# Late expert tiles: per-matrix weight loads and routed rows three tiles ahead

### What is the reference?

```python
x = x + _L0_attn_a_ref(_layernorm(x), ...)     # 16 heads of 16, causal
x = x + _L0_ffn_ref(_layernorm(x), ...)
x = x + _L0_attn_b_ref(_layernorm(x), ...)     # state h, 16 numbers per feature:
                                               #   h = dA_t * h + dBx_t;  y_t = sum_n h * C_t
x = x + _L0_ffn_ref(_layernorm(x), ...)

# _L0_ffn_ref: 8 experts, the best 2 per token
top_vals, top_idx = jax.lax.top_k(x @ router_w, 2)
importance = softmax(top_vals)
gate = silu(einsum('th,ehf->etf', x, w1))      # w1, w3: 256 x 512 per expert
up = einsum('th,ehf->etf', x, w3)
expert_out = einsum('etf,efh->eth', gate * up, w2)
```

### What was edited?

The load of a late tile is taken apart. Each of its three matrices has its own semaphore and is asked for when the last reader of the same buffer, two tiles earlier, is done: the gate product for the first, the upper product for the second, the lower product for the third. TensorE waits for each matrix where it reads it. The routed rows have four buffers in place of three, and are asked for three tiles ahead, behind the turn and GpSimd's reading of the tile four earlier. The instructions of TensorE, VectorE, ScalarE and GpSimd keep their order.

```diff
-        NX, NY = 3, 4
+        NX, NY = 4, 4
...
-        t_weights = [sem(f"t_weights{i}") for i in range(2)]
+        t_gate_in, t_raise_in, t_lower_in = ([sem(f"t_{name}_in{i}") for i in range(2)] for name in ("gate", "raise", "lower"))
...
-            def load_tile(i):
+            def load_weights(i, k, free, landed):
+
                 if i >= 2:
-                    sp.wait_ge(t_out, i - 1)
+                    sp.wait_ge(free, i - 1)
                 e = sp.value_load(ffn.tile_expert[0:1, EARLY + i:EARLY + i + 1], min_val=0, max_val=E - 1)
-                for w, w_dram in zip(tw[i % 2], ffn.weights):
-                    sp.dma_start(w[:, :, :], w_dram[bass.ds(e, 1)].rearrange("a (c p) f -> p (a c) f", p=P)).then_inc(t_weights[i % 2], 16)
+                sp.dma_start(tw[i % 2][k][:, :, :],
+                             ffn.weights[k][bass.ds(e, 1)].rearrange("a (c p) f -> p (a c) f", p=P)).then_inc(landed[i % 2], 16)
+
+            def load_first(i):
+                load_weights(i, 0, t_gate, t_gate_in)
+                load_weights(i, 1, t_up, t_raise_in)
+
+            def load_rows(i):
                 if i >= NX:
                     sp.wait_ge(t_turned, i - NX + 1)
                     sp.wait_ge(t_read, i - NX + 1)
...
+            for i in range(NX - 1):
+                load_rows(i)
+            load_first(0)
             for i in range(LATE):
-                load_tile(i)
+                if i + 1 < LATE:
+                    load_first(i + 1)
+                load_weights(i, 2, t_out, t_lower_in)
+                if i + NX - 1 < LATE:
+                    load_rows(i + NX - 1)
...
             def gate(i):
-                pe.wait_ge(t_weights[i % 2], 48 * (i // 2 + 1))
+                pe.wait_ge(t_gate_in[i % 2], 16 * (i // 2 + 1))
...
             def raise_(i):
...
+                pe.wait_ge(t_raise_in[i % 2], 16 * (i // 2 + 1))
...
             def lower(i):
                 pe.wait_ge(t_hT, i + 1)
+                pe.wait_ge(t_lower_in[i % 2], 16 * (i // 2 + 1))
```

### What does the profiler show before the change?

The page is one execution under the profiler, slowest core; times in us unless marked ns, Lnnn a source line. Parts: engine busy times, 40 slices in busy tenths (PEclk is TensorE's granted clock), DMA queues, the critical chain, the costliest instruction groups (busy, mean ns, idle before and its releaser), DMA issues. The chain is left out here.

```text
span 2876.1 us, 28372 instructions
## 1 busy us (share of the span) xinstructions
PE 2068.4 (72%) x8482; PEld 1133.9 (39%) x8483; DVE 1295.4 (45%) x2436; ACT 961.6 (33%) x1743; POOL 692.8 (24%) x837
## 2 busy tenths in 40 slices
PE   3788888888849965655655656646667863999998
PEld 1344444444425632322322322323333321566665
DVE  4555554555232224443433443433559994222222
ACT  1244334343412225433413423423425530222222
POOL 0001110111113422311321321321323422344443
PEclk9699999999969987877768778867878985999999
DMA  5521443134045230223223213213210002622221
GB/s 156 93 52 39 90 90 75 42 63 90 24 136 144 46 90 26 77 77 92 77 65 93 77 65 94 76 64 92 72 54 6 17 23 98 175 45 45 45 44 29
DMA packets 140824, 205.39 MB, mean 71 GB/s; under 512 B 16528, under 2 KB 101328, under 8 KB 137552
## 3 DMA queue, kind: packets, MB, share of 16 engines
q1 hardware_dynamic: 108848, 155.79, 19.3%
q0 software_dynamic: 31872, 48.30, 8.3%
HBM read 144.17 MB, written 61.55 MB: 72 GB/s over the span
## 5 line engine op out<-in xcount | busy, mean ns | idle before, releaser
L1945 DVE TENSOR_TENSOR ma_hC<-ma_hs,ma_bC 128x1024 f32<-128x1024 f32 x128 | 156.0, 1219 | 510.8 <-issue 475.9
L2081 PE MATMUL ma_yp<-ma_hC,cf 128*128 128x512 f32 x512 | 306.9, 732 | 0.6 <-DVE ma_hC L1945 0.6
L1935 DVE TENSOR_TENSOR_SCAN ma_hs<-ma_dA,ma_dBx 128x1024 f32<-128x1024 f32 x128 | 300.4, 2347 | 0.0
L458 DVE TENSOR_REDUCE rowmax<-mx 128x1 f32<-128x384 f32 (+3 forms) x352 | 211.9, 638 | 149.6 <-PE mx L605 146.2
L386 ACT ACTIVATE probs<-sc 128x384 f32<-128x384 f32 (+1 forms) x384 | 184.0, 528 | 247.2 <-PE sc L636 245.4
L2089 PE MATMUL ma_tile_g<-cf,ma_txin 128*128 128x128 f32 x80 | 27.0, 440 | 331.0 <-DMA ma_txin<-expert_rows_f 331.0
L1324 DVE TENSOR_TENSOR f_hid<-f_gate,f_up_p 128x512 f32<-128x512 f32 x104 | 71.5, 688 | 400.9 <-PE f_up_p L1374 400.9
L1369 PE MATMUL f_gate_p<-f_w,f_exT 128*128 x416 | 200.2, 604 | 2.1 <-ACT f_exT L1288 1.3
L1392 PE MATMUL f_out_p<-f_w,f_hT 128*128 x832 | 199.2, 383 | 2.7 <-ACT f_hT L1296 1.5
L1374 PE MATMUL f_up_p<-f_w,f_exT 128*128 x416 | 195.8, 593 | 0.0
L603 PE MATMUL mx<-KS,QS 96*128 96x384 bf16 (+3 forms) x512 | 147.8, 335 | 66.3 <-DVE rowmax L458 58.7
(11 more groups left out here) (276 smaller groups left out, 3504.8 us busy)
## 6 DMA issues: line engine op xcount, KB each, us to landing
ma_tw<-in_w_dram SPq DMA_DIRECT2D x120, 512.0 KB, 4.6
f_w<-in_w_dram SPq DMA_DIRECT2D x48, 512.0 KB, 4.8
f_xin<-expert_rows_f POOLq DMA_DIRECT2D x104, 132.5 KB, 2.4
qk_parts<-parts SPq DMA_DIRECT2D x8, 1536.0 KB, 6.1
QS<-qk_parts SPq DMA_DIRECT2D x16, 384.0 KB, 8.6
KS<-qk_parts SPq DMA_DIRECT2D x16, 384.0 KB, 10.0
ma_txin<-expert_rows_f SPq DMA_DIRECT2D x40, 132.5 KB, 5.7
QS<-qk_parts SPq DMA_DIRECT2D x16, 256.0 KB, 10.7
```

Source lines behind the costliest of these rows:

```text
L458: nc.vector.tensor_reduce(rowmax[:, i, h:h + n], mx[u % 2][:, 0:n * (i + 1) * P].rearrange("p (h k) -> p h k", h=n), AX.X, ALU.max).then_i ...
L1935: nc.vector.tensor_tensor_scan(hs[n % 2][:, :, :].rearrange(flat), dA[n % AHEAD][:, :, :].rearrange(flat), dBx[n % 2][:, :, :].rearrange(f ...
L1945: nc.vector.tensor_tensor(hC[n % 2][:, :, :], hs[n % 2][:, :, :], both(bC), ALU.mult).then_inc(hC_ready, 1)
L2081: last = nc.tensor.matmul(yp[:, c, :], ident, hC[n % 2][:, c, :], start=n == 0, stop=n == NS - 1)
```

### What were the times without the change?

| What | Value |
|---|---|
| Time, median of 2 runs | 2881.26 us (2880.23 to 2882.29) |
| The profiled execution: time / span in the trace | 2877.9 us / 2876.1 us |
| Late tiles: first to last turn of routed rows, start | 1081.8 to 2099.1 us |
| Busy over the span: TensorE / VectorE / ScalarE / GpSimd | 72% / 45% / 33% / 24% |
| Busy from 1500 to 1600 us, same order | 59.21 / 36.88 / 36.26 / 17.03 us |
| Busy from 2200 to 2300 us (no late tiles), same order | 77.57 / 97.51 / 46.42 / 39.75 us |
| Routed rows of a late tile: issue to landing, median | 5.7 us |
| One weight matrix of a late tile: issue to landing, median | 4.6 us |

### What did the forecast say?

The prediction took TensorE to bound the late expert tiles, by a wait for routed rows. From 2881 us it took 331 for that wait and 60 for the clock, and added 45 given back: 2535 us, range 2475 to 2615 us.

### Did it help?

Run time went down by 14.3%.

| | Before | After |
|---|---|---|
| Time, median of 2 runs | 2881.26 us (2880.23 to 2882.29) | 2464.01 us (2463.68 to 2464.34) |
| Profiled execution: time / span | 2877.9 / 2876.1 us | 2464.34 / 2462.5 us |
| First to last turn of routed rows | 1081.8 to 2099.1 us | 1081.3 to 1689.7 us |
| One weight matrix, issue to landing, median | 4.6 us | 3.9 us |
| Routed rows, issue to landing, median | 5.7 us | 3.7 us |

The change takes 417 us away; the ratio of the times is 0.8568, with a 95% interval of 0.8523 to 0.8613.

A forecast was written before the change was run, and what follows sets the result against it.

The forecast's parts named there:

- The wait lies on the path and goes as a whole: Late expert tiles: nearly all 331.0 us of TensorE's idle time before the turn of the routed rows would go.
- The weights must come earlier as well: Late tiles' loads: rows three tiles ahead, each weight four half-steps before reading; about 8.3 us off 25.8 us a pair.
- The gain from the clock: TensorE in late tiles: fewer slow products behind waits, 1 to 2 us a pair, 40 to 80 us in all.
- Time given back: Late tiles: waits of GpSimd and ScalarE come out more at the quicker pace, costing 30 to 50 us.
- SyncE's queue as the next limit: In-order loads held up by GpSimd every tile, gate waiting for weights: time near 2880 us; chance of within 2%: 0.03.

### Why the direction was right and the size too small

The main cause: before, TensorE sat idle for 331.0 us before the turn of the routed rows, because their load was asked for only after the lower product that comes right before that turn, behind three weight loads. In the kernel before, SyncE waits for that product 38 times, and one such tile runs like this (start, duration; the lower product on TensorE, then SyncE's three weight loads and the rows; the turn starts at 1524.87 us):

```profile
SPq L1641 <- PE ma_tile_t L2119: 900.8, 38, 65.7
```

```profile
1512.74 1.89 PE L2119 MATMUL ma_tile_t<-ma_tw,ma_thT 128*128 128x256 f32 x8
```

```profile
1515.38 1.40 SPq L1643 DMA_DIRECT2D ma_tw<-in_w_dram  x3
1517.61 0.35 SPq L1648 DMA_DIRECT2D ma_txin<-expert_rows_f  x1
```

After the change that wait is zero. The idle time also lowered TensorE's clock, and 92.5 us more came from the same products at a higher clock. The prediction was 2535 us, with a range of 2475 to 2615 us; measured were 2464 us. Of the 71 us between them, 32.5 are a gain from the clock that was put too low, 30.4 are time given back that was put too high, and the other 8 lie outside the stretch and between executions.

- **The wait lies on the path and goes as a whole: right.** The prediction took off 331 us. In the stretch from the first to the last turn, no wait for rows or weights is left, and VectorE's idle time before its product with C falls from 510.8 to 131.2 us over the whole kernel. TensorE still sets the pace, as predicted: it is busy for 502.8 of the stretch's 608.4 us, VectorE for 436.6.
- **The weights must come earlier as well (the change moves both): shown.** With the rows alone asked for ahead, the kernel took 2706.5 us, and TensorE waited 169.7 us for weights instead. With the weights alone split, it took 2766.2 us, and 220.9 us of the wait for rows were left. The two halves alone save 171 and 111 us, 282 in sum, and together 417 us: each alone still leaves a wait in most tiles, and with it most or all of the slow clock.
- **The gain from the clock: mis-sized, 92.5 us where the prediction put 60.** It expected products behind a wait to get faster, by 1 to 2 us for each pair of states (one late tile); 92.5 / 40 is 2.3 us. The step that failed was the choice of row. The prediction read the cost of the slow clock from a gate product that took 3.62 us. That product was slow behind another wait, for scaled rows, as TensorE's timeline of the kernel before shows (start, duration, idle before and releaser):

```profile
1503.71 1.09 PE L2113 MATMUL ma_tile_t<-cf,ma_thid 128*128 128x128 f32 x4 [9.69 <-ACT ma_tyo L1838]
1504.59 3.62 PE L2096 MATMUL ma_tile_g<-ma_tw,ma_txT 128*128 128x512 f32 x4
```

  That wait is still there after the change, and gate products still take 672 ns on average (689 before). Behind the wait for rows stand other products: the turn itself, preparation of the next batch, the spread of C and the sum over states. In the tile whose rows came at 1524.87 us, they went like this in the kernel before:

```profile
1525.35 1.06 PE L2019 MATMUL ma_pp<-cf,ma_xh 128*128 128x128 f32 x4
1526.21 0.63 PE L2073 MATMUL ma_bC<-ma_bcs,ma_spread 96*128 96x512 bf16 x1
1526.63 3.23 PE L2081 MATMUL ma_yp<-ma_hC,cf 128*128 128x512 f32 x4
```

  From the start of the turn to the end of the sum over states this is 1529.86 - 1524.87 = 4.99 us. After the change the same four kinds of products take 2.76 us where no wait stands before them (1220.99 to 1223.75 us in its trace). So about 2.2 us were lost in this tile. The groups of four such products in the stretch, before (busy us, mean ns):

```profile
L2081 PE MATMUL ma_yp<-ma_hC,cf 128*128 128x512 f32 x308 | 189.7, 749 | 0.0
...
L2073 PE MATMUL ma_bC<-ma_bcs,ma_spread 96*128 96x512 bf16 x78 | 38.9, 499 | 0.0
...
L2089 PE MATMUL ma_tile_g<-cf,ma_txin 128*128 128x128 f32 x79 | 26.8, 440 | 331.0 <-DMA ma_txin<-expert_rows_f 331.0
L2036 PE MATMUL ma_pp<-ma_xc,ma_wdt 128*64 128x512 f32 x20 | 17.4, 1023 | 0.0
```

  and after:

```profile
L2095 PE MATMUL ma_yp<-ma_hC,cf 128*128 128x512 f32 x308 | 145.1, 592 | 0.0
...
L2087 PE MATMUL ma_bC<-ma_bcs,ma_spread 96*128 96x512 bf16 x78 | 30.6, 392 | 0.0
...
L2103 PE MATMUL ma_tile_g<-cf,ma_txin 128*128 128x128 f32 x80 | 15.6, 277 | 0.1
...
L2050 PE MATMUL ma_pp<-ma_xc,ma_wdt 128*64 128x512 f32 x20 | 9.7, 605 | 0.0
```

  These four groups give 44.6 + 8.3 + 11.2 + 7.7 = 71.8 of the 92.5 us. That it is the clock, and not quieter transfers, was shown by itself: the kernel before, with ten repeated products put into each wait and the transfers as late as ever, had its own TensorE work (without the repeated products) fall from 595.3 to 498.3 us and took 2799.9 us, 73.5 us less. The granted clock was 0.77 in the stretch before, a mix of the 1.2 and 2.4 GHz levels, 0.91 after and 0.94 with those products. The Trainium skill describes a case of this kind in "TensorE: Matmul & The Clock Gate", section "HAM oscillation": a wait for DMA in each round lets the clock drop, and the next round starts slow. The trace agrees, with 749 ns a product of the sum over states before and 592 ns after.
- **Time given back: mis-sized, 15 us where the prediction put 45.** It expected other waits of TensorE, for GpSimd and ScalarE above all, to grow at the quicker pace, by an estimate that was worked out from no row. TensorE's other idle time in the stretch rose from 91.0 to 105.6 us. The wait for scaled rows, held up by GpSimd, went from 44.4 to 50.9 us, and that for VectorE's product with B from 35.6 to 43.3 us; so the quicker pace exposed little. Why so little was not tested.
- **SyncE's queue as the next limit: rejected.** The strongest way to no gain was that GpSimd holds up the in-order queue of loads in every tile. It does so in 13 waits, 191.6 us in all, as the largest of SyncE's waits after the change shows. TensorE waits for no weights all the same: the loads are asked for early enough to absorb it, and in the longest holds TensorE itself stands behind GpSimd's work, at the wait for scaled rows (9.85 us up to 1341.66 us, where the queue is held until 1340.9 us).

```profile
SPq L1653 <- POOL ma_trow_w L1716: 191.6, 13, 39.8
```

With these terms as measured, and from the span of the kernel before, the sum is 2876.1 - 331.0 - 92.5 + 14.6 - 4.7 (outside the stretch) = 2462.5 us, the span of the profiled execution.

### What carries over to other kernels?

Look at what an engine does right before it waits for a transfer: if the transfer is asked for only after that very instruction, its whole latency is a wait. Here asking ahead removed the wait for rows as a whole, where taking weights out of their way left 220.9 of 331.0 us. Ask for every operand of the step ahead, since the next-latest one takes over the wait. Price a repeated wait of TensorE twice, as idle time and as slow products behind it, and read the second from the products that follow this wait in program order, not from any slow product nearby: when the wait moved to the weights, it was the gate product that became slow, 1021 ns against 689.

### What did the runs show of the hardware that was not expected?

- A shorter wait need not give back any clock. With waits of 5.7 us in place of 8.7 us (weights alone split), TensorE's work took 603.1 us against 595.3 us; with 2.8 us left of each wait (seven repeated products) half of the loss came back, and with 0.4 us (13.7 / 38, ten products) all of it. Why the first of these won nothing was not tested.
- Loads landed sooner though the stretch moved 126 GB/s in place of 76: a weight matrix took 3.9 us in place of 4.6, the rows 3.7 us in place of 5.7. This goes with asking for the weights one by one: with the weights alone split, rows took 3.8 us and a matrix 3.3; with the rows alone asked for ahead, and the three matrices still in one go, 5.5 and 4.7. What in the split does it was not tested.
- GpSimd's conversion of row numbers took 0.78 us in the median in place of 0.18 us, and the engine was busy for 276.1 us in place of 239.5 us. A conversion that starts less than 0.3 us after the end of GpSimd's own scatter instruction took 0.5 us or more each time, in both kernels, and most others 0.18 or 0.19 us. Before, 12 of the 40 started so, after the change 24; with the rows alone asked for ahead it was 24 too, with the weights alone split 12. So the longer median goes with the rows lying ready when the scatter ends. Why the conversion is slow there was not tested, nor what else makes GpSimd's busy time longer.
